# Layer 2's conditioning: one summed matrix per batch in place of a low-rank product and a base product

## What was changed

The pairs `As` come in with their ranks on partitions. For each batch, ScalarE and VectorE scale the stacked `Bs` (128 x 256) by the batch's weights and split it (`scaled_round`, `scaled_residue`); TensorE multiplies it by the stacked `As` into one bank (`effective_sum`); VectorE adds the base matrix there (`effective_base`); and ScalarE and VectorE split the sum (`effective_round`, `effective_residue`). The batch is then conditioned by this one matrix (`cond2`). Unsplit copies of `Bs` and the base are kept by three more ScalarE copies while the weights are loaded. For batch 0 the matrix is made ahead of the combining of its gathered rows, for later batches in steps 0 to 2 of the batch before.

```diff
-            def low_rank_and_base(b):
+            def effective_sum(b):
+                pe.wait_ge(*w_ready(0, C_L2 + 1))
+                pe.wait_ge(*eff_dve(b, 1))
+                for k in range(KD):
+                    mm = mm3(B(b % 2, 0)[:, D * k:D * k + D], *part2(0, k), B_hi, B_lo, True, True)
+                mm.then_inc(eff_sum.sem, 1)
+
+            def cond2(b):
                 u = b % 2
-                pe.wait_ge(*w_ready(0, CHUNKS))
+                pe.wait_ge(*eff_dve(b, 2 + KD))
                 pe.wait_ge(*x2_lo(b, 1))
-                for k in range(KD):
-                    mm = mm3(B(u, 2)[:], *part2(0, k), x_hi[u][:, k, :], x_lo[u][:, k, :], k == 0, k == KD - 1)
-                mm.then_inc(hA_ready.sem, 1)
                 for m in range(KD):
                     for k in range(KD):
-                        mm3(B(u, m)[:], *part2(2 + k, m), x_hi[u][:, k, :], x_lo[u][:, k, :], k == 0, False)
-
-            def low_rank_back(b):
-                u = b % 2
-                pe.wait_ge(*hA(b, 1))
-                for m in range(KD):
-                    mm3(B(u, m)[:], *part2(1, m), hid_hi[u][:, 0, :], hid_lo[u][:, 0, :], False,
-                        True).then_inc(l2c_ready.sem, 1)
+                        cols = slice(P * m, P * m + P)
+                        mm = mm3(B(u, m)[:], eff_hi[u][k][:, cols], eff_lo[u][k][:, cols], x_hi[u][:, k, :], x_lo[u][:, k, :],
+                                 k == 0, k == KD - 1)
+                    mm.then_inc(l2c_ready.sem, 1)
...
+            effective_sum(0)
             rows_transposed(0)
-            low_rank_and_base(0)
-            low_rank_back(0)
+            cond2(0)
             scores2(0)
...
-                        if m == 2:
+                        if m == 1:
+                            effective_sum(b + 1)
+                        elif m == 2:
                             rows_transposed(b + 1)
                         elif m == 5:
-                            low_rank_and_base(b + 1)
-                        elif m == 6:
-                            low_rank_back(b + 1)
+                            cond2(b + 1)
                         elif m == 7:
                             scores2(b + 1)
...
+                if c >= 1:
+                    kept_f = B_f if c == 1 else base_f[:, D * (c - 2):D * (c - 2) + D]
+                    nc.scalar.activation(kept_f, raw[g % 2][:, 1024:1024 + D], ACT.Copy)
...
-            def low_rank_round(b):
-                u = b % 2
-                act.wait_ge(*hA_ready(b, 1))
-                act.wait_ge(*er_scaled(0, 1))
-                nc.scalar.activation(hid_hi[u][:, 0, :], B(u, 2)[:], ACT.Identity,
-                                     scale=cond_er[:, b:b + 1]).then_inc(hA_hi.sem, 1)
+            def scaled_round(b):
+                if b == 0:
+                    act.wait_ge(*w_hi_act(0, ACT_SPLIT.index(C_L2 + 1) + 1))
+                    act.wait_ge(*er_scaled(0, 1))
+                else:
+                    act.wait_ge(*eff_sum(b - 1, 1))
+                nc.scalar.activation(B_hi, B_f, ACT.Identity, scale=cond_er[:, b:b + 1]).then_inc(eff_act.sem, 1)
+
+            def effective_round(b):
+                act.wait_ge(*eff_dve(b, 2))
+                for k in range(KD):
+                    nc.scalar.activation(eff_hi[b % 2][k], B(b % 2, 0)[:, D * k:D * k + D], ACT.Copy
+                                         ).then_inc(eff_act.sem, 1)
...
-            def low_rank_residue(b):
-                u = b % 2
-                dve.wait_ge(*hA_hi(b, 1))
-                v.scalar_tensor_tensor(hid_lo[u][:, 0, :], B(u, 2)[:], cond_er[:, b:b + 1],
-                                       hid_hi[u][:, 0, :].bitcast(F32), ALU.mult, ALU.subtract).then_inc(hA.sem, 1)
+            def scaled_residue(b):
+                dve.wait_ge(*eff_act(b, 1))
+                v.scalar_tensor_tensor(B_lo, B_f, cond_er[:, b:b + 1], B_hi.bitcast(F32), ALU.mult,
+                                       ALU.subtract).then_inc(eff_dve.sem, 1)
+
+            def effective_base(b):
+                dve.wait_ge(*eff_sum(b, 1))
+                v.tensor_tensor(B(b % 2, 0)[:], B(b % 2, 0)[:], base_f, ALU.add).then_inc(eff_dve.sem, 1)
+
+            def effective_residue(b):
+                dve.wait_ge(*eff_act(b, 1 + KD))
+                for k in range(KD):
+                    v.tensor_tensor(eff_lo[b % 2][k], B(b % 2, 0)[:, D * k:D * k + D], eff_hi[b % 2][k].bitcast(F32),
+                                    ALU.subtract).then_inc(eff_dve.sem, 1)
...
+            scaled_residue(0)
+            effective_base(0)
+            effective_residue(0)
             for t in range(NT):
                 combine(0, t)
             add_experts(0)
             x2_residue(0)
-            low_rank_residue(0)
             cond2_residue(0)
...
                     if m == 1 and b > 0:
                         add_ffn(b - 1)
-                    if m == 3 and b + 1 < BATCH:
-                        add_experts(b + 1)
+                    if b + 1 < BATCH:
+                        if m == 0:
+                            scaled_residue(b + 1)
+                        elif m == 1:
+                            effective_base(b + 1)
+                        elif m == 2:
+                            effective_residue(b + 1)
+                        elif m == 3:
+                            add_experts(b + 1)
...
-                        if b + 1 < BATCH:
-                            low_rank_residue(b + 1)
```

More of the change, by code:

```diff
@@ L261, in build @@
         er_scaled = sig("er_scaled", 0)
-        hA, l2c_x = sig("hA", 1), sig("l2c_x", 2)
+        eff_dve, l2c_x = sig("eff_dve", 2 + KD), sig("l2c_x", 2)
         f2_ready, f2_gelu, f2_hi, f2_hid = (sig(n, 8) for n in ("f2_ready", "f2_gelu", "f2_hi", "f2_hid"))
@@ L296, in build @@
         rwT_sb, cwT_sb, wbc_sb = sig_thrice("rwT_sb", 2, "cwT_sb", 2, "wbc_sb", 1)
-        sh_up, hA_ready = sig_then("sh_up", 2, "hA_ready", 1)
-        sh_out, hA_hi = sig_then("sh_out", 2, "hA_hi", 1)
+        sh_up, eff_sum = sig_then("sh_up", 2, "eff_sum", 1)
+        sh_out, eff_act = sig_then("sh_out", 2, "eff_act", 1 + KD)
         up_ready, g3_ready = sig_then("up_ready", 8, "g3_ready", TILES3)
@@ L401, in build @@
         ysb = [F[i % 2][:, i // 2, :] for i in range(4)]
+        B_f, base_f = G[1][:, 3 * T:3 * T + D], G[0][:, 3 * T:3 * T + KD * D]
+        B_hi, B_lo = we_hi[:, 0:D], we_hi[:, D:2 * D]
+        eff_hi, eff_lo = ([[part[(C_L2 + KD * u + k) % W_SLOTS][:, CW2:CW2 + D] for k in range(KD)] for u in U]
+                          for part in (w_hi, w_lo))
         vrows = VW[:].rearrange("p a (r d) -> p (a r) d", d=D)
@@ L1669, in scores2_out @@
                 nc.scalar.activation(G[b % 2][:, 0:T], B(b % 2, 2)[:], ACT.Copy).then_inc(sc_sb.sem, 1)
+            scaled_round(0)
+            effective_round(0)
             x2_round(0)
-            low_rank_round(0)
             cond2_round(0)
@@ L1685, in _ @@
                     if b + 1 < BATCH:
-                        if m == 3:
+                        if m == 0:
+                            scaled_round(b + 1)
+                        elif m == 2:
+                            effective_round(b + 1)
+                        elif m == 3:
                             x2_round(b + 1)
-                        elif m == 5:
-                            low_rank_round(b + 1)
                         elif m == 6:
@@ L2900, in layouts @@
     f["b2rows"] = np.concatenate([i["L1_ffn_sb2"][None], i["L1_ffn_eb2"]])
-    A_er = i["L2_cond_As"].reshape(COND * RANK2, D).T
+    A_er = i["L2_cond_As"].reshape(COND * RANK2, D)
     B_er = i["L2_cond_Bs"].transpose(0, 2, 1).reshape(COND * RANK2, D)
     W1, W2 = i["L2_ffn_W1"], i["L2_ffn_W2"]
-    cond = np.split(side(cols(A_er), B_er, cols(i["L2_cond_W_base"].T)), 4, axis=1)
+    cond = np.split(side(A_er, B_er, cols(i["L2_cond_W_base"].T)), 4, axis=1)
     f["l2"] = np.stack([side(cols(W1[:, 256 * a:256 * a + 256]), cols(W2[256 * a:256 * a + 256]), cond[a])
```

## The computation

```python
def _L2_cond_ref(x, w, W_base, b_base, As, Bs):
    R = 16
    ALPHA = 32.0
    SCALING = ALPHA / R
    out = jnp.einsum('btc,oc->bto', x, W_base) + b_base
    h = jnp.einsum('btc,erc->bter', x, As)
    lora = jnp.einsum('bter,eor,be->bto', h, Bs, w)
    return out + lora * SCALING
...
x = x + _L2_ffn_ref(_L2_cond_ref(x, cond_8, L2_cond_W_base, ...), L2_ffn_w_router, L2_ffn_W1, ...)
```

## The kernel as it stood

| what | before |
|---|---|
| time, median of 3 runs | 1450.21 us (1444.69 to 1450.72) |
| profiled execution: its time, its span | 1452.24 us, 1449.8 us |
| PE, matmul busy | 1294.8 us (89%) |
| DVE busy | 1013.6 us (70%) |
| ACT busy | 571.9 us (39%) |
| POOL busy | 630.2 us (43%) |
| 617 to 660 us (gathers and conditioning of batch 0): PE busy, granted clock | 15.60 of 43 us, 0.64 |
| 700 to 740 us (the MLP of one batch, the conditioning of the next): PE, DVE, ACT busy, granted clock | 36.73, 31.32, 21.02 of 40 us, 1.00 |

### Profiler output for the unedited kernel

How to read it: one execution, slowest core, us unless ns; L and a number is a source line. 1 busy time by engine, 2 the same in 40 slices (tenths; PEclk the granted TensorE clock), 3 DMA queues, 4 the chain that set the end, 5 groups by cost and what they waited for, 6 DMA issues and landing times.

```text
span 1449.8 us, 18766 instructions
## 1 busy us (share of the span) xinstructions
PE 1294.8 (89%) x6536; PEld 1096.3 (76%) x6536; DVE 1013.6 (70%) x1854; ACT 571.9 (39%) x960; POOL 630.2 (43%) x339
## 2 busy tenths in 40 slices
PE   5999899998994899938998999989899999997798
PEld 4998687897682799827776888877788777875687
DVE  7599777599763555538767333499639984799986
ACT  3401423302411688714545454533443344432342
POOL 4320105720006566573204561485436442655691
PEclk9899999899986899959999999999889999997799
DMA  5310102400007689851103458224212252232000
GB/s 189 145 41 19 29 16 73 146 30 1 0 1 261 217 280 310 270 175 49 40 1 127 163 167 298 66 66 163 79 64 102 87 203 66 81 116 102 0 1 29
DMA packets 45886, 154.96 MB, mean 107 GB/s; under 512 B 6993, under 2 KB 7777, under 8 KB 45665
## 3 DMA queue, kind: packets, MB, share of 16 engines
q1 hardware_dynamic: 38848, 136.08, 28.0%
q0 software_dynamic: 4608, 12.59, 2.7%
q10 hardware_dynamic: 2336, 5.11, 1.0%
HBM read 120.98 MB, written 32.77 MB: 106 GB/s over the span
## 4 chain that ended last, share of the span: by engine, by line
PE 58%; DVE 22%; issue 7%; POOL 6%; ACT 4%; DMA 2%; SPq 0%; DVEq 0%; ACTq 0%; POOLq 0%
PE bank L442 17%; PE bank L445 16%; PE bank L446 16%; DVE G L498 3%; DVE bank L2478 2%; POOL xs L687 2%; DVE F L2502 2%; DVE acc L2502 2%; PE bank L1233 1%; POOL VW L498 1%; POOL w_lo L679 1%; POOL VW L692 1%; PE bank L1056 1%; PE bank L862 1%; PE bank L1378 1%
## 5 line engine op out<-in xcount | busy, mean ns | idle before, releaser
L442 PE MATMUL bank<-x_hi,w_hi 128*128 128x512 f32 (+1 forms) x560 | 220.9, 394 | 27.8 <-POOL w_lo L679 7.4
L445 PE MATMUL bank<-x_lo,w_hi 128*128 128x512 f32 (+1 forms) x560 | 214.8, 384 | 0.0
L446 PE MATMUL bank<-x_hi,w_lo 128*128 128x512 f32 (+1 forms) x560 | 213.8, 382 | 0.0
L725 POOL TENSOR_TENSOR w_lo<-raw,w_hi 128x1024 fp32r<-128x1024 f32 x36 | 89.2, 2478 | 193.6 <-ACT w_hi L1723 181.5
L442 PEld LDWEIGHTS bank<-x_hi,w_hi 128*128 128x128 f32 x560 | 110.8, 198 | 54.1 <-issue 19.1
L1824 ACT ACTIVATE hid_hi<-bank 128x512 fp32r<-128x512 f32 x96 | 57.5, 598 | 216.6 <-DVE bank L2478 216.6
L442 PE MATMUL bank<-hid_hi,w_hi 128*128 128x512 f32 x328 | 133.1, 406 | 10.6 <-DVE hid_lo L2433 7.6
L445 PE MATMUL bank<-hid_lo,w_hi 128*128 128x512 f32 x328 | 131.1, 400 | 0.0
L446 PE MATMUL bank<-hid_hi,w_lo 128*128 128x512 f32 x328 | 129.9, 396 | 0.0
L446 PEld LDWEIGHTS bank<-x_hi,w_lo 128*128 128x128 f32 x560 | 111.2, 199 | 19.7
L445 PEld LDWEIGHTS bank<-x_lo,w_hi 128*128 128x128 f32 x560 | 111.4, 199 | 18.0
(11 more groups left out here) (468 smaller groups left out, 3531.6 us busy)
## 6 DMA issues: line engine op xcount, KB each, us to landing
raw<-in_skill SPq DMA_DIRECT2D x32, 768.0 KB, 4.3
raw<-in_l1e SPq DMA_DIRECT2D x20, 513.0 KB, 5.1
base<-xs SPq DMA_DIRECT2D x38, 256.0 KB, 4.4
ys<-F SPq DMA_DIRECT2D x38, 256.0 KB, 4.9
VW<-in_l1e SPq DMA_DIRECT2D x18, 513.0 KB, 5.4
w_hi<-kept SPq DMA_DIRECT2D x12, 768.0 KB, 4.3
w_lo<-kept SPq DMA_DIRECT2D x12, 768.0 KB, 5.8
raw<-in_l0c SPq DMA_DIRECT2D x12, 512.0 KB, 3.7
```

Source lines behind the costliest of these rows:

```text
L442: i = nc.tensor.matmul(out, sh, mh, start=first, stop=False)
L445: nc.tensor.matmul(out, sh, ml, start=False, stop=False)
L446: return nc.tensor.matmul(out, sl, mh, start=False, stop=last)
L725: nc.gpsimd.tensor_tensor(lo[:, UP3], src[:, UP3], hi[:, UP3].bitcast(F32), ALU.subtract).then_inc(w_up_ready.sem, 1)
```

## Expected

Layer 2 was taken as bounded by TensorE in most of its loop, batch 0's conditioning as a serial chain. Gains of 3.1 us (batch 0) and 5.1 us (batches 1 to 3), together 8.2, took 1450.2 to 1442 us, range 1437 to 1448.

## On the chip

Change in run time: -0.67%.

The changed kernel takes 1438.89 us (median of 20 runs, 1433.4 to 1442.34) beside 1449.06 us for the kernel before (20 runs). The ratio is 0.9933, with a 95% interval of 0.9918 to 0.9947: by the ratio 9.7 us faster (7.7 to 11.9). The forecast was 1442 us, 8.2 us faster.

A forecast was written before the change was run, and what follows sets the result against it.

The forecast's parts named there:

- TensorE sets the pace of the loop: Most of layer 2's loop: bounded by TensorE, 0.23 us per 512-column pass at full clock, waiting only about 1 us at a time.
- the rounding of the hidden ranks leaving batch 0's serial chain: Batch 0's conditioning: 12 slow passes, 5.1 us, with no rounding in between; part of the 3.1 us gain, not sized alone.
- 1.7 us each, 5.1 us together: Layer 2, batches 1 to 3: net gain of 1.7 us per batch, 5.1 us for three.
- 2.7 us for the passes: Batches 1 to 3, TensorE: 12 fewer conditioning passes at 0.23 us save 2.7 us per batch.
- 0.7 us for building the batch's matrix: Batches 1 to 3, TensorE: six added 256-column passes at an estimated 0.12 us each cost 0.7 us per batch.
- the wait ahead of the scores: Batches 1 to 3: a wait of 0.3 us before the scores takes a little more from the gain.
- the 0.6 us that was feared but said to overlap: Steps 0 to 2: new VectorE and ScalarE pieces push TensorE's awaited remainder some 0.6 us, overlapping 0.7 us of added passes.
- 3.1 us for batch 0's start: Batch 0: scores start near 650 instead of 653.19 us, about 3.1 us gained, all on the path.
- building batch 0's matrix would take 5 us and hide behind the gathers: Before batch 0's combining: 5 us chain from near 627 us; slip absorbed, as the fourth combining awaits its gather until 637.02.
- The way it could have ended slower: Batch 0's chain outlasts gathers, VectorE paces batches: 3 us late, 0.5 us more per batch, about 1455 us; slower 0.06.

## Afterwards

### Why the prediction was right, and which terms were off

- **The main cause of the gain is that TensorE conditions each batch in 12 passes of 512 columns in place of 24.** With the twelve passes issued twice in batches 1 to 3, the kernel was back at 0.9988 of the old time (0.9960 to 1.0016) and the step from batch to batch went from 31.1 to 33.8 us, 12 x 0.227 us. With batch 0's issued twice, the stretch from its first pass to its scores went from 6.35 and 5.87 us (two traces) to 8.61 us; the kernel lost 2.7 us by the ratios, whose intervals overlap. The old kernel, with its low-rank passes left out and nothing else new, ran in 0.9916 of its time (0.9886 to 0.9945).
- The prediction said that TensorE sets the pace of the loop, because it waits only about 1 us at a time. Right: the passes issued a second time in the loop cost their full length, none of it in waits.
- It also counted on the rounding of the hidden ranks leaving batch 0's serial chain. That was worth nothing: TensorE had not waited for it. In the first trace of the kernel before, the first pass on the rounded ranks (`hid_hi`) stands 0.23 us behind the pass ahead of it:

```profile
649.88 0.39 PE L446 MATMUL bank<-x_hi,w_last 128*128 128x512 f32 x1
650.11 0.39 PE L442 MATMUL bank<-hid_hi,w_hi 128*128 128x512 f32 x1
```

- For batches 1 to 3 it counted 1.7 us each, 5.1 us together: 2.7 us for the passes, less 0.7 us for building the batch's matrix, less 0.3 us for a wait ahead of the scores. Measured were about 6.0 us. The step from one batch to the next fell from 33.2 to 31.1 us, twice; the last stretch, from step 5 of batch 2 to layer 3's first product, which builds no matrix, fell by 2.5 us; and batch 0's MLP, which builds batch 1's matrix and conditions nothing up to its step 5, took 0.7 us more (15.5 us with building against 14.81 us without, with the clock falling in both). The mis-sized term is the wait ahead of the scores, 0.9 us over three batches: it did not come. The first product of the scores begins 0.23 us behind the product ahead of it, and the next one 0.34 us later, where it was 0.23 to 0.24 us before the change.
- Two smaller errors cancelled. A matrix cost 0.5 us of a step in the loop, while its six 256-column passes alone are 0.7 us; and the passes gave back 2.6 us of a step, not 2.7 (33.2 us before, 30.6 us with 12 passes and no building). TensorE stood waiting where the building goes, for VectorE to add the MLP's update to x (1.04 us ahead of the transposes before, 0.70 after), and the building's passes took up part of that wait. The remainder behind it came about 0.07 us later by TensorE's wait (1.17 to 1.19 against 1.11 us), not the 0.6 us that was feared but said to overlap.
- It counted 3.1 us for batch 0's start, from its first conditioning pass to its scores, and got 3.5 us on the mean of two traces each (10.03 and 9.10 us before, 6.35 and 5.87 us after). The passes at the lower clock were as assumed, 0.43 us apart, but the clock rose before the twelve were done: in the first trace the last three were 0.23 us apart. When it rises scatters, so the size is uncertain: over all eight traces the five with 12 passes took 5.87 to 6.72 us and the three with 24 took 8.61 to 10.03 us, 2.9 us apart on the means.
- It said that building batch 0's matrix would take 5 us and hide behind the gathers. Nearly right. It took 5.3 us from the last weight remainder. In the first trace the fourth combining still began only as its gather landed, but with no slack: VectorE was free for it at 636.62 us, and the gather ended at 636.64. In three other traces with this code the fourth combining still waited 0.9 to 1.3 us for its gather. In the second trace of the changed kernel the four combinings followed each other without a wait from 634.70 us on, and the chain of waits ran through the building of the matrix, which was then on the path. What that cost is not measured; that trace's stretch from layer 1 to the first conditioning product, 30.15 us, lies inside the range of the kernel before (29.84 and 30.85).
- The sum of what was measured, 3.5 + 2.1 + 2.1 + 2.5 - 0.7 = 9.5 us, stands against 9.7 us (7.7 to 11.9) by the timed runs. Each kernel was traced twice: the profiled spans differ by 12.7 us in the first pair and by 5.1 us in the second, and layer 2 by 9.7 and 9.0 us. The rest, 3.0 us more and 3.9 us less, lies outside layer 2 and scatters from run to run.
- The way it could have ended slower, VectorE becoming the pace of the loop, did not come: VectorE's busy time in a 40 us stretch of the loop rose from 31.32 to 33.74 us, and TensorE's waits on its remainders from 3.3 to 3.5 us over three.

### What to carry to other kernels

A low-rank update that is shared by many tokens can be multiplied into its base matrix first: here the price was six passes of 256 columns for each batch of 512 tokens, the gain twelve of 512. Put the building where the busiest engine already waits for something else, and it costs less than its own length (0.5 us of 0.7 here). Before a stretch is credited to a change, trace the same code twice: here the stretch with the gathers differed by up to 1.7 us between traces of code that was the same up to there (29.32 to 31.01 us), and a fall of the clock by 1.6 us.

### What the runs showed of the hardware

TensorE's granted clock fell to its lower level (0.51 over 657.82 to 661 us in the second trace of the changed kernel, which is 1.2 of 2.4 GHz) for some 3 us at the start of batch 0's MLP in seven of eight traces, each time after a wait of TensorE of 2.75 to 3.24 us. It stayed at 1.00 only in the first trace of the kernel before, whose wait was 2.76 us; the second trace of that kernel, with a wait of the same 2.76 us, fell. The cost was 1.6 us (14.81 against 13.19 us). The time to rise from the lower level also varied: in the first trace of before the passes were still slow 5.2 us into the conditioning, in that of the changed kernel they were fast 3.9 us into it. The Trainium skill (TensorE: Matmul & The Clock Gate, Part 1) says that "the default state is throttled, and activity releases the throttle", and that the point of the change varies from run to run. The two traces of before agree with the second: 14 (the last in part) and 9 of batch 0's 24 conditioning passes ran slow. What decides it in one run was not tried here.

A gather of GpSimd takes 0.95 us, but one that starts while VectorE subtracts two operands in SBUF takes up to 2.25 us. Timelines of the first trace of before, VectorE and GpSimd:

```profile
621.33 1.49 DVE L2335 TENSOR_TENSOR w_lo<-raw,w_hi 128x1280 fp32r<-128x1280 f32 x1 [3.46 <-ACT w_hi L1646]
625.13 1.49 DVE L2335 TENSOR_TENSOR w_last<-raw,w_last 128x1280 fp32r<-128x1280 f32 x1 [2.31 <-ACT w_last L1646]
```

```profile
620.29 0.95 POOL L692 DMA_INDIRECT VW<-ys,idx  x1 [0.30 <-issue]
621.54 2.10 POOL L692 DMA_INDIRECT VW<-ys,idx  x1 [0.30 <-issue]
623.94 0.95 POOL L692 DMA_INDIRECT VW<-ys,idx  x1 [0.30 <-issue]
625.19 2.25 POOL L692 DMA_INDIRECT VW<-ys,idx  x1 [0.30 <-issue]
```

The Trainium skill (GPSIMD Engine Reference, Specifications) lists GpSimd's SBUF interfaces as shared with VectorE, with contention for instructions that have two SBUF inputs; the 1.15 and 1.30 us that these two gathers took longer agree. What they share is their end, 0.82 us behind the end of the subtraction in both. In the eight traces all 23 gathers that started during such a subtraction of 128x1280 ended 0.81 to 0.86 us behind it, while the seven that were already under way when one began kept 0.94 to 0.95 us. A gather that started at 639.54 us in the same trace, while VectorE read one operand from a PSUM bank, also took 0.95 us. How many gathers are hit depends on when the weights land, and is a likely part of the scatter of the stretch from layer 1 to the first conditioning product; it was not tried by itself.
